# One tile of rows in 48 lists fetched row by row by SyncE instead of by a GpSimd gather

**Trace summary.** One profiled execution on the slowest core, in us unless ns is written; L12 is line 12 of the kernel. 1 busy time (PEld: TensorE's weight loads), 2 busy tenths in 40 slices (PEclk: granted clock), 3 DMA queues, 4 the chain that ended last, 5 costly groups with the idle time before them and its releaser, 6 DMA issues.

```text
span 3085.5 us, 48759 instructions
## 1 busy us (share of the span) xinstructions
PE 2370.6 (77%) x13352; PEld 1918.0 (62%) x13353; DVE 1308.6 (42%) x3180; ACT 880.6 (29%) x1917; POOL 1663.8 (54%) x1768
## 2 busy tenths in 40 slices
PE   1478878885777877777777777777778889939998
PEld 0366666664555655555565555666666667619998
DVE  8433333333333333333333333343344348974444
ACT  8222222221111121111111111111112227715544
POOL 3566666665666666666656566665665530014553
PEclk6699889997888988898888888888899989959999
DMA  9655545553434444344434334344344437711111
GB/s 313 193 150 155 147 144 151 153 148 123 122 118 121 121 129 120 119 125 121 121 119 122 116 117 121 116 120 120 117 123 125 118 100 223 241 45 41 45 45 34
DMA packets 236404, 393.59 MB, mean 128 GB/s; under 512 B 39795, under 2 KB 156533, under 8 KB 236318
## 3 DMA queue, kind: packets, MB, share of 16 engines
q0 software_dynamic: 81296, 217.87, 25.1%
q1 hardware_dynamic: 154206, 173.95, 17.5%
q10 hardware_dynamic: 816, 0.79, 0.1%
HBM read 308.79 MB, written 83.67 MB: 127 GB/s over the span
## 4 chain that ended last, share of the span: by engine, by line
PE 44%; another core or an unknown queue 19%; issue 17%; DVE 10%; DVEq 5%; ACT 3%; DMA 1%; POOL 0%; SPq 0%; ACTq 0%; POOLq 0%
PE ps L1739 9%; PE ps L1588 8%; PE ps L1509 4%; PE ps L1511 3%; PE ps L1598 3%; PE ps L1680 3%; PE ps L1636 3%; PE ps L1554 2%; DVEq L444 2%; PE ps L1618 2%; PE ps L1494 2%; DVE onehot L854 1%; PE ps L1606 1%; PE ps L1676 1%
## 5 line engine op out<-in xcount | busy, mean ns | idle before, releaser
L692 POOL DMA_INDIRECT gath_raw<-xtab,srcI x1563 | 1477.6, 945 | 939.3 <-issue 434.4
L1509 PE MATMUL ps<-gath_raw,onehot 128*128 128x256 f16 x1956 | 498.6, 289 | 172.5 <-issue 96.3
L1511 PE MATMUL ps<-gath_raw,onehot 128*128 128x257 f16 x1956 | 500.1, 290 | 17.8 <-issue 17.5
L854 DVE SCALAR_TENSOR_TENSOR onehot<-ps,blkbase,dstF 128x512 f32 x489 | 355.6, 745 | 346.6 <-issue 238.7
L1588 PE MATMUL ps<-work,w_s 128*128 128x256 f32 x1568 | 434.3, 434 | 47.9 <-issue 46.5
L1588 PEld LDWEIGHTS ps<-work,w_s 128*128 128x128 f32 x1568 | 335.4, 220 | 110.2 <-issue 54.9
L1509 PEld LDWEIGHTS ps<-gath_raw,onehot 128*128 x1956 | 200.1, 102 | 255.4 <-issue 222.2
L928 DVE BATCH_NORM_STATS2 stats<-ps 128x6 f32<-128x256 f32 x196 | 74.5, 422 | 582.0 <-PE ps L1636 279.5
L1739 PE MATMUL ps<-split_raw 128*128 128x256 f32 x2376 | 293.8, 285 | 3.8 <-DVE split_raw L1219 2.3
L1739 PEld LDWEIGHTS ps<-split_raw 128*128 128x128 f32 x2376 | 288.0, 192 | 5.4 <-DVE split_raw L1219 3.4
L1554 PE MATMUL ps<-wkv_s,work 128*128 128x256 f32 x784 | 222.3, 446 | 82.0 <-ACT work L1320 81.1
(11 more groups left out here) (216 smaller groups left out, 3003.0 us busy)
## 6 DMA issues: line engine op xcount, KB each, us to landing
work<-x_in SPq DMA_DIRECT2D x98, 256.0 KB
gath_raw<-xtab,srcI POOLq DMA_INDIRECT x1563
agg<-x_in SPq DMA_DIRECT2D x14, 896.0 KB, 7.5
xt_d<-work SPq DMA_DIRECT2D x49, 256.0 KB
q_d<-work SPq DMA_DIRECT2D x49, 256.0 KB
work<-q_d SPq DMA_DIRECT2D x49, 256.0 KB
work<-xt_d SPq DMA_DIRECT2D x49, 256.0 KB
lin_d<-wkv_s SPq DMA_DIRECT2D x49, 256.0 KB
```

The lines of the kernel that those rows point to most:

```text
L692: e.indirect_dma_start(out=gath[:, TPG * s + t, 0:2 * D], out_offset=None, in_=xtab[:, :], in_offset=bass.IndirectOffsetOnAxis(ap=srcI[:, ...
L854: v.scalar_tensor_tensor(out=onehots[:, ds(p % OHN * TPG, TPG), :], in0=ps[:, columns:columns + 1, 0:P].to_broadcast(shape), scalar=blkbas ...
L1509: t.matmul(ps[:, ds(BG + k % 2, 1), 0:D], oh, gath[:, r, 0:D], start=False, stop=False, skip_group_check=True)
L1511: last = t.matmul(ps[:, ds(BG + k % 2, 1), 0:AGW], oh, gath[:, r, D:2 * D + 1], start=False, stop=q == TPG - 1, skip_group_check=True)
```

**Old kernel.**

| | before |
|---|---|
| device time, median of three | 3077.22 us |
| profiled execution, its own time | 3087.24 us |
| its span | 3085.5 us |
| TensorE matmuls busy | 2370.6 us (77%) |
| VectorE busy | 1308.6 us (42%) |
| GpSimd busy | 1663.8 us (54%) |
| GpSimd lists (line 692) | 1563, 945 ns each |
| 1250 to 2350 us, in the message stage | 706 lists, TensorE busy 853.02 us, GpSimd busy 667.20 us |
| granted TensorE clock in that stretch | 0.88 |
| share of the DMA engines in that stretch | 0.41 |

**Reference program.**

```python
def _mean_aggregate(x, edge_index, num_nodes):
    src, dst = (edge_index[0], edge_index[1])
    msgs = x[src]
    summed = jax.ops.segment_sum(msgs, dst, num_segments=num_nodes)
    counts = jax.ops.segment_sum(jnp.ones((edge_index.shape[1],), x.dtype), dst, num_segments=num_nodes)
    return summed / jnp.maximum(counts, 1.0)[:, None]
...
agg = _mean_aggregate(x, edge_index, x.shape[0])
...
msg = jnp.einsum('nlhd,nhdv,nlh->nlhv', Q, KV, Z) * L
msg = msg.reshape(N, L, C) @ Wm
msg = _layernorm(msg, g1, b1)
h = jnp.concatenate([x, msg], axis=-1) @ W1
h = jax.nn.relu(h) @ W2
```

**Patch.** In the message stage, from the fourth step to the forty-second, the last tile of the last group of every odd-numbered step (20 tiles in all) is left out of GpSimd's lists. SyncE loads the tile's 128 node numbers into its registers, 16 at a time, and starts one 1 KB transfer per row into a buffer of its own. The 128 rows are cut into eight parts of 16, four in each of the two steps' `m_io`, between the loads and stores that SyncE makes anyway; the tile is multiplied in segment 5 of the odd step. TensorE waits there for the rows of both kinds. More steps of the key stage's SyncE loop are written out, and the last seven of the message stage's.

```diff
+ROWB = 16
+ROWPARTS = 4
+LONE = list(range(1, MFULL // 2))
+LONEG = [KG * NSUP + MG * (2 * j + 1) + MG - 1 for j in LONE]
...
+        lone = work[:, 6656:6656 + GROW // 2].bitcast(f16)
+        lone_i = wq_s[0:1, 0, 0:P].bitcast(i32)
...
-            steps(e, k_io, NSUP, 3, 2)
+            steps(e, k_io, NSUP, 3, 11)
...
+            def lone_list(j):
+
+                o = lone_group(j) * GE + (TPG - 1) * P
+                of = src[o:o + P] if isinstance(j, int) else src[ds(o, P)]
+                e.dma_start(lone_i, of.rearrange("(o e) -> o e", o=1)).then_inc(lone_idx, 16)
+
+            def lone_rows(j, part):
+
+                if part == 0:
+                    e.wait_ge(lone_idx, 16 * j)
+                    alone(e, stood)
+                    e.wait_ge(grp_used, lone_group(j - 1) + 1)
+                    alone(e, stood)
+                _, v = nc.values_load_multi_w_load_instructions(
+                    lone_i[:, part * ROWB:(part + 1) * ROWB], engines=[mybir.EngineType.SP], min_val=0, max_val=NPAD - 1,
+                    skip_runtime_bounds_check_because="node numbers below the count of nodes")
+                for k in range(ROWB):
+                    a = part * ROWB + k
+                    e.dma_start(lone[a:a + 1, 0:2 * D], xtab[ds(v[k], 1), :]).then_inc(lone_in, 16)
+
             def m_io(i, s, j):
-                if not (isinstance(i, int) and i == NSUP - 1):
+                by_row = not isinstance(i, int)
+                last = isinstance(i, int) and i == NSUP - 1
+                if not last:
                     if past(i, 1):
                         e.wait_ge(m_xs, i)
                         e.wait_ge(m_nd_ps, i)
                     m_load(i + 1, 1 - s)
+                if by_row:
+                    lone_rows(j, ROWPARTS * s)
                 if past(i, 2):
                     e.wait_ge(m_r, i - 1)
                     e.dma_start(rows(r_d, 2 * i - 4), mr[s]).then_inc(r_out[s], 16)
-                if not (isinstance(i, int) and i == NSUP - 1):
+                if by_row:
+                    lone_rows(j, ROWPARTS * s + 1)
+                if not last:
                     if past(i, 1):
                         e.wait_ge(l_ps, i)
                     m_load_xT(i + 1, 1 - s)
+                if by_row:
+                    lone_rows(j, ROWPARTS * s + 2)
                 if past(i, 1):
                     l_store(i - 1, 1 - s)
+                if by_row:
+                    lone_rows(j, ROWPARTS * s + 3)
+                if isinstance(i, int) and i == 1:
+                    lone_list(1)
+                if by_row and s == 1:
+                    lone_list(j + 1)
-            steps(e, m_io, NSUP, 2)
+            steps(e, m_io, MFULL, 2)
...
-                    if g * TPG + t >= NG * TPG - GPAD:
+                    if g * TPG + t >= NG * TPG - GPAD or g in LONEG and t == TPG - 1:
                         continue
...
                     e.wait_ge(rows_in[slot], landed)
+                    if row is not None:
+                        e.wait_ge(lone_in, 16 * P * row)
...
-                        r = TPG * slot + q
-                        t.matmul(ps[:, ds(BG + k % 2, 1), 0:D], oh, gath[:, r, 0:D], start=False, stop=False,
+                        of = lone if row is not None and q == TPG - 1 else gath[:, TPG * slot + q, :]
+                        t.matmul(ps[:, ds(BG + k % 2, 1), 0:D], oh, of[:, 0:D], start=False, stop=False,
                                  skip_group_check=True)
```

More of the change, by code:

```diff
@@ L58 @@
 AGW = D + 1
+ROWB = 16
+ROWPARTS = 4
+LONE = list(range(1, MFULL // 2))
+LONEG = [KG * NSUP + MG * (2 * j + 1) + MG - 1 for j in LONE]
 assert NBLK % 2 == 0 and NSEL % 2 == 1 and NBLK % BPB == 0 and NBLK % PCH == 0 and NG * GE >= E and NG <= CH * P
-assert 0 < LASTC < P and KG * 3 == RING and MG == RING and MFULL % 2 == 0
+assert ROWPARTS * ROWB * 2 == P and (LONEG[-1] + 1) * GE <= E and 0 < LASTC < P and KG * 3 == RING and MG == RING and MFULL % 2 == 0
 def past(i, k):
@@ L263, in build @@
         grp_used = sem("grp_used")
+        lone_in = sem("lone_in")
+        lone_idx = sem("lone_idx")
+        lone_one = sem("lone_one")
         rows_in = [sem(f"rows_in{i}") for i in range(RING)]
@@ L460, in m_groups, with lone_group, lent_at @@
             return MG - 1 if isinstance(i, int) and i >= MFULL else MG
+        def lone_group(j):
+            return KG * NSUP + MG * (2 * j + 1) + MG - 1
+        def lent_at(g):
+            return len([o for o in LONEG if o <= g and o % RING == g % RING])
         def place(g):
@@ L592, in m_io @@
                     m_load_xT(i + 1, 1 - s)
+                if by_row:
+                    lone_rows(j, ROWPARTS * s + 2)
                 if past(i, 1):
                     l_store(i - 1, 1 - s)
-            steps(e, m_io, NSUP, 2)
+                if by_row:
[5 more added lines that the diff above has]
+            steps(e, m_io, MFULL, 2)
+            e.wait_ge(lone_idx, 16 * (MFULL // 2))
+            for i in range(MFULL, NSUP):
+                m_io(i, i % 2, i // 2)
             e.wait_ge(m_r, NSUP - 1)
@@ L1371, in m_body @@
                 last.then_inc(m_xs, 1)
+            e.wait_ge(q_out[2], 16 * len(range(2, NSUP, 3)))
+            a.activation(lone[:, 2 * D:2 * D + 1], ones[:, 0:1], ACT.Copy).then_inc(lone_one, 1)
             steps(e, m_body, NSUP, 2)
@@ L1495, in transposes, with seg @@
                 return last
-            def seg(slot, use, first, more, end):
+            def seg(slot, use, first, more, end, lent=0, row=None, landed=None):
                 padded = max(0, (use * RING + slot + 1) * TPG - (NG * TPG - GPAD)) if isinstance(use, int) else 0
-                landed = 16 * TPG * use + 16 * (TPG - min(TPG, padded))
+                if landed is None:
+                    landed = 16 * TPG * use + 16 * (TPG - min(TPG, padded)) - 16 * lent
                 with e.Fori(more, end + 1):
@@ L1507, in seg @@
                         oh = onehot[:, ds(p % OHN, 1), q, :]
-                        r = TPG * slot + q
-                        t.matmul(ps[:, ds(BG + k % 2, 1), 0:D], oh, gath[:, r, 0:D], start=False, stop=False,
+                        of = lone if row is not None and q == TPG - 1 else gath[:, TPG * slot + q, :]
+                        t.matmul(ps[:, ds(BG + k % 2, 1), 0:D], oh, of[:, 0:D], start=False, stop=False,
                                  skip_group_check=True)
-                        last = t.matmul(ps[:, ds(BG + k % 2, 1), 0:AGW], oh, gath[:, r, D:2 * D + 1], start=False,
+                        last = t.matmul(ps[:, ds(BG + k % 2, 1), 0:AGW], oh, of[:, D:2 * D + 1], start=False,
                                         stop=q == TPG - 1, skip_group_check=True)
@@ L1577, in _, with use_at, m_seg @@
             e.wait_ge(wts_in, 16 * len(later_loads))
+            def use_at(t):
+                return (KG * NSUP + t) // RING
+            def m_seg(i, s, j, t, span):
+                slot, use = m_place(i, t)
+                if isinstance(i, int):
+                    seg(slot, use, *span, lent_at(m_first(i) + t))
+                elif t == MG - 1:
+                    lists = j * (2 * TPG - 1) + TPG * (use_at(t) + s + 1) + 1 - s
+                    seg(slot, use, *span, row=j if s else None, landed=lists * 16)
+                else:
+                    seg(slot, use, *span)
             def m_hidden(i, s, j, h):
@@ L1622, in m_body @@
                 spans = seg_values(e, mybir.EngineType.PE, g0, 1)
-                seg(*m_place(i, 0), *spans[0])
+                m_seg(i, s, j, 0, spans[0])
                 if past(i, 1):
@@ L1626, in m_body @@
                 spans += seg_values(e, mybir.EngineType.PE, g0 + 1, m_groups(i) - 1)
-                seg(*m_place(i, 1), *spans[1])
+                m_seg(i, s, j, 1, spans[1])
                 if past(i, 1):
@@ L1631, in m_body @@
                 transposes(BB, mmsg).then_inc(m_msgT_ps, 1)
-                seg(*m_place(i, 2), *spans[2])
+                m_seg(i, s, j, 2, spans[2])
                 e.wait_ge(m_msgT, i + 1)
@@ L1640, in m_body @@
                     l_product(i - 1, 1 - s)
-                seg(*m_place(i, 3), *spans[3])
+                m_seg(i, s, j, 3, spans[3])
                 if past(i, 1):
                     m_mlp_out(i - 1)
-                seg(*m_place(i, 4), *spans[4])
+                m_seg(i, s, j, 4, spans[4])
                 e.wait_ge(m_yn, i + 1)
@@ L1647, in m_body @@
                 for k in range(5, m_groups(i)):
-                    seg(*m_place(i, k), *spans[k])
+                    m_seg(i, s, j, k, spans[k])
+            e.wait_ge(lone_one, 1)
             steps(e, m_body, MFULL, 2)
@@ L1654, in _ @@
             for k, g in enumerate(tail):
-                seg(*place(g), *seg_values(e, mybir.EngineType.PE, g, 1)[0])
+                seg(*place(g), *seg_values(e, mybir.EngineType.PE, g, 1)[0], lent_at(g))
                 if k < 2:
```

**Outcome.** The kernel now needs 22.2% more time.

The changed kernel took 3758.45 us (3743.2 to 3773.19) against 3075.42 us for the kernel before on the same chip: a ratio of 1.2222, with a 95% interval of 1.2195 to 1.2249. It is 683 us slower, 34 us for each of the 20 pairs of steps that fetch a tile row by row.

The account below looks back on a forecast made before the run. The prediction took GpSimd and TensorE to set the pace in turn, through the ring of fetched rows. 60 us of delay less 12 us of gain, on 3075.42 us before, led to a forecast of 3125 us, range 3052 to 3215 us.

Parts of the forecast that it names:

- 0.4 us a row, 51 us for the 128 rows of two steps of 75 us, SyncE holds it: SyncE, message stage: issuing a row costs about 0.4 us, 128 rows 51 us, which fits in two steps of 75 us.
- The 0.23 us that I priced a row from: SyncE: the time one transfer of a single row took to issue, used for the price of about 0.4 us a row.
- The 0.20 us between two transfers: SyncE: the gap between two transfers with addresses from registers and no wait between them, used for the price of a row.
- Only the last 32 rows are late, by up to 9 us: Segment 5: last two parts start only after TensorE's product, need 16 us against 6.8 us; up to 9 us late every second step.
- Part is paid back by fuller rings: Message stage: GpSimd goes on gathering during the delay, so fuller rings afterwards pay back part of it; no separate size given.
- 12 us of the 25 us of lists come through: GpSimd, message stage: 20 lists removed, 25 us in all; 10 to 15 us counted as gain, 12 us in the forecast.

**Why the prediction was wrong.**

The forecast was 3125 us with a range up to 3215; the kernel took 3758 us. The direction was right, the size was off fourteen times over: 48 us expected, 683 us measured. The direction came from a delay of the last rows alone, which is not what slowed the kernel, so it was right by luck in part.

**The main cause.** SyncE's instruction stream became the slowest thing in the kernel. In the message stage each pair of steps took 74.8 us before; in the changed kernel SyncE needs 107.8 us for one, 83.3 us for 128 row issues and 24.5 us for the rest, and TensorE stood for it 821.4 us in all, 41 us a pair. From 800 to 2960 us SyncE itself waited for other engines for 2.5 us. With the same bytes in 8 transfers per pair, everything else as changed, the kernel took 3097 us against 3107 us for the kernel before beside it.

**"0.4 us a row, 51 us for the 128 rows of two steps of 75 us, SyncE holds it": the step that failed.** The 0.4 us is right for a row with no list beside it (0.41 us), but it was carried to a place where GpSimd's lists run beside it. There a part of 16 rows took 12 to 15 us instead of 6.4, on average 0.65 us a row over the pair. With the lists of the stage left out, all 2560 rows took 0.41 us and the pair 75.7 us; with the lists moving 32 bytes a row instead of 1 KB the kernel stayed at 3819 us. So the stretch, about 31 us a pair or 610 us in all, is most of the 683 us, and it comes with the lists, not with their bytes. The 0.23 us that I priced a row from stood at 4.97 us, before GpSimd's first list at 95.0 us. The 0.20 us between two transfers stood at 1201.6 us, with lists beside it, and happened to be undisturbed; the transfer after it, a load of the attention input, took 0.35 us to issue there and up to 1.01 us elsewhere in the kernel before. One instance could not show that.

**The rest of SyncE's work was left out.** I set 51 us of rows against 75 us of time as if SyncE were otherwise free. Its own transfers, eight loads of 16 registers and the jump at the loop's end (2.7 us in the pair of the changed kernel looked at, 0.2 us with 64 issues) are another 23 us in the run without lists. 52.7 us of rows and 23.0 us of the rest make 75.7 us, against 74.8 us for a pair before: the budget was gone even without any stretch.

**"Only the last 32 rows are late, by up to 9 us": wrong in kind.** It supposed that SyncE waits for TensorE's product before the last two parts. SyncE was behind everywhere: in the pair looked at, TensorE reached segment 5, where the rows are used, with 68 of them not yet started and waited 41.4 us. When TensorE did not wait for the rows at all, the kernel still took 3625 us against 3110, as the next step's load of the attention input came late from the same stream. With 64 transfers of two rows a pair SyncE does stand for the product again (10 waits with 36.6 us in 1100 us), and that kernel was 7.6% slower than before.

**"Part is paid back by fuller rings": no.** The ring of fetched rows holds six groups. It fills and GpSimd stands: its waits for a freed group rose from 119.6 to 393.6 us in the 1100 us looked at. A stop of 41 us a pair is more than the room of the stage: TensorE was busy for 29 us of a step of 37.4 us before.

**"12 us of the 25 us of lists come through": borne out.** The kernel with 8 transfers a pair has the 20 lists removed and is 10 us faster (ratio 0.9966, 0.9934 to 0.9997, so 1 to 21 us). That is net of 31.9 us that TensorE still waited for its rows.

**The granted clock is no cause.** It fell from 0.88 to 0.81 over the span. In the wait of 41.4 us above it stood at 0.50, the 1.2 GHz level, from 1757.2 to 1763.6 us, when TensorE had been idle since 1732.5 us. TensorE's busy time did not grow (2354.2 us, 2370.6 before).

The Trainium skill, page "DMA: Bandwidth & Descriptors", section "SWDGE vs HWDGE vs iDMA", gives anything irregular to GpSimd. This case agrees: a list of 128 rows holds GpSimd for 0.95 us and the 0.30 us after it, and a list's worth of rows held SyncE for 83.3 us.

**What to carry to other kernels.**

A sequencer that only starts transfers has a budget too, and busy time does not show it: add up every issue, register load and wait of its loop and set the sum against the loop's length. Price an issue from rows in the same stage, with the same neighbours, and look at the spread of that one line, not at one clean instance. A fetch by rows needs pieces large enough that their number is small: here 8 transfers a pair cost nothing, 64 cost 7.6%, 128 cost 22%. But the 8 and the 64 fetched neighbouring rows, which is not what a gather asks for. A loop written out long has a price too: look at its jump.

**What the runs showed of the hardware.**

GpSimd's indirect lists hold up SyncE's instruction stream, register operations and transfers alike, in pieces of about 0.70 us; a row costs 0.41 us without lists and 0.95 us with eleven lists in 15 us, 0.76 us of delay for each list (0.64 to 0.84 us as the mean over whole runs, among the four kernels with lists and at least 64 issues a pair). Lists of 4 KB do it as much as lists of 128 KB. What in a list does it stays open.

Not every instruction beside a list is held. In the kernel before, the load of `x_in`, which stands right behind SyncE's waits, took 372 to 434 ns in all its 49 instances; the load of `q_d` behind it took 5 to 1010 ns. So the sign stood in that trace: the load of `q_d` that took 0.35 us at 1201.83 was seen at twice that elsewhere, lists running beside it both times (timeline of SyncE's transfers, kernel before):

```profile
2414.69 0.71 SPq L569 DMA_DIRECT2D work<-q_d  x1
```

The jump back to the start of SyncE's loop took 2.0 to 2.7 us with 128 rows a pair written out in it and 0.2 us with 64; the instruction queue moved 142 to 151 packets in the first case, 55 in the second.

The Trainium skill, page "DMA: Bandwidth & Descriptors", section "SWDGE vs HWDGE vs iDMA", says that transfers issued from SyncE are immune to the interference that VectorE works on GpSimd's descriptor writing. That is another interference, and no run here tests it; what the runs show is that they are not free of GpSimd's lists themselves.
